# Four-layer conditional residual kernel: weights of two groups gathered, sums and a bias moved from TensorE to ScalarE and VectorE, stores on two queues

### Which function is being tuned?

```python
def reference(x, cond, l1_id, l2_id, sess, seq_len, channels, ...):   # x: [128, 32, 512]
    x = x + einsum('bct,bcd->bdt', x, W0[cond])             # one of 16 32x32 matrices per row
    x = x + lora(x, L1_A[l1_id], L1_B[l1_id])               # rank 16
    g = x @ W_gate.T + lora(...) * 0.5                      # 512 -> 1376
    u = x @ W_up.T + lora(...) * 0.5
    act = silu(g) * u
    x = x + act @ W_down.T + lora(act, ...) * 0.5
    xm = x * (channel < channels)                           # channel mask
    h = gelu(einsum('bct,bch->bht', xm, W_sess[sess]) + b_sess[sess])     # 32 -> 64
    x = x + (einsum('bht,hs->bst', h, W2) + b2) * (t < seq_len)           # 64 -> 32
    return x
```

### What was edited?

Head: W0 of groups 2 and 3 is fetched from DRAM by two indirect gathers (128 rows of 32 numbers each), and VectorE adds the identity to each; groups 0 and 1 are picked by VectorE alone. The index for the gathers of the next layer is computed after these picks. Tail: the sum of the first six chunks for the LATE half is copied to SBUF once by ScalarE and written back to the other PSUM bank by ScalarE, without identity products; b2 is added in place in PSUM by VectorE, without the products with ones; the residual of group 1 goes from VectorE to GpSimd, that of group 2 is shared, columns 0 to 383 GpSimd and 384 to 511 VectorE; the store of group 2 is issued from ScalarE's queue. With the identity and ones products go the tiles and the load that fed them.

```diff
@@ GpSimd
-            pool.wait_ge(d_w0, 16)
-            pool.wait_ge(s_chosen0, 1)
-            for g in POOL_PICK:
-                pick_w0(nc.gpsimd, g).then_inc(s_pick_pool, 1)
             pool.wait_ge(s_idx, 1)
+            for i in range(G - PICKED):
+                gather(w0got[:, i, :], w0r, idx0, i, d_w0got[i])
+            pool.wait_ge(s_idx, 2)
             pool.wait_ge(d_x[0], 16)
             for q in range(Q):
                 gather(aguraw[:, q, :], agu_t, idx2, q, d_agu[q])
...
             residual(0)
+            residual(1)
             pool.wait_ge(s_gl_dve, 2)
-            residual(2)
+            residual(2, slice(0, SPLIT))
@@ ScalarE
-            copy(kept_h[:], xp[:, G - 1, steps_of(LATE)], s_kept_h)
+            copy(kept[:], xp[:, G - 1, steps_of(LATE)], s_kept)
...
             x3_high(2)
+            act.wait_ge(s_kept, 1)
+            act.wait_ge(s_x3f, 1)
+            copy(x3_sums(LATE), kept[:], s_moved)
             x3_high(3)
...
             copy(fo[:, G - 1, steps_of(LATE)], x3whole[:], s_under)
+            act.wait_ge(s_f2, 3)
+            act.wait_ge(s_f2_dve, 1)
+            nc.scalar.dma_start(out[2 * P:3 * P, :], fo[:, 2, :]).then_inc(d_out[0], 16)
@@ VectorE
+            def w0_add(g):
+                dve.wait_ge(d_w0got[g - PICKED], 16)
+                nc.vector.tensor_tensor(w0sel[:, g, :], w0got[:, g - PICKED, :], w0raw[:, :, NA0], ALU.add).then_inc(s_summed, 1)
...
-            indices(idx2, I_C2, Q, I_P2, RK)
+            indices(idx0, I_C0 + PICKED, G - PICKED, I_P0, CH)
...
-            pick_w0(nc.vector, 0).then_inc(s_pick_dve, 1)
+            pick_w0(0).then_inc(s_pick, 1)
             w0_sum(0)
+            pick_w0(1).then_inc(s_pick, 1)
             w0_plus(0)
             w0_sum(1)
-            pick_w0(nc.vector, 2).then_inc(s_pick_dve, 1)
+            indices(idx2, I_C2, Q, I_P2, RK)
             w0_plus(1)
-            w0_sum(2)
-            w0_sum(3)
+            w0_add(2)
+            w0_add(3)
             w0_plus(2)
             w0_plus(3)
...
-            low(kept_l[:], xp[:, G - 1, steps_of(LATE)], kept_h[:], s_kept)
...
+            def add_b2(n):
+                dve.wait_ge(d_small, 32)
+                if n < LATE:
+                    dve.wait_ge(s_under, 1)
+                else:
+                    dve.wait_ge(s_x3whole, 1)
+                nc.vector.tensor_scalar(x3_sums(n), x3_sums(n), b2col[:, 0:1], None, ALU.add).then_inc(s_with_b2, 1)
...
             gelu_high(2)
             gelu_low(2, (0, 1))
-            residual(1)
+            add_b2(G - 1)
+            add_b2(LATE)
             gelu_high(3)
             gelu_low(3, (0, 1))
             bias_and_mask(2)
             lay_over(3)
+            residual(2, slice(SPLIT, T))
             lay_over(LATE)
@@ TensorE
             layer3_b(1)
-            pe.wait_ge(s_x3f, 1)
-            pe.wait_ge(s_identr, 1)
-            for part in (kept_h, kept_l):
-                mm(x3_sums(LATE), identr[:], part[:], part is kept_h, False)
+            pe.wait_ge(s_moved, 1)
             downs_half(LATE, (0,))
...
             layer3_b(2, (0,))
-            bias(G - 1)
             layer3_a_late()
-            bias(LATE)
             layer3_b(2, (1,))
             layer3_b(G - 1)
             layer3_b_late()
```

More of the change, by code:

```diff
@@ L47 @@
 DVE_LOW = (2, 3)
+SPLIT = 3 * T // 4
 WRAW, WRING, BRING, DRAW, DRING, ARING = 3, 2, 3, 3, 5, 6
@@ L50 @@
 ADRAW = 3
-POOL_PICK = (1, 3)
+PICKED = 2
 AW = 32
@@ L61 @@
 I_KIND = I_CD + AS
-NI = I_KIND + NA0
+I_P0 = I_KIND + NA0
+NI = I_P0 + 1
 K_CH, K_AD, K_BLOCK, K_ROWS = 0, 1, 2, 2 + GB
@@ L83, in build_program @@
     w0t = given("w0t", [P, CH * KINDS])
+    w0r = given("w0r", [NA0 * CH, CH])
     b1t = given("b1t", [P, KH * P])
@@ L96, in build_program @@
     b2t = given("b2t", [P, 1])
-    b2r = given("b2r", [P, P])
     out = nc.dram_tensor("out", [NT, T], F32, kind="ExternalOutput").ap()
@@ L130, in build_program @@
         lead = sb("lead", [P, 1], F32)
-        identr = sb("identr", [P, P], R32)
         idt = sb("idt", [P, NI + NK], I32)
+        idx0 = sb("idx0", [P, G - PICKED], I32)
         idx3, idx2, idxd = sb("idx3", [P, 2 * G], I32), sb("idx2", [P, Q], I32), sb("idxd", [P, AS], I32)
@@ L140, in build_program @@
         b2col = sb("b2col", [P, 1], F32)
-        b2row, b2parts, ones = sb("b2row", [P, P], F32), sb("b2parts", [P, P], R32), sb("ones", [P, T // 2], R32)
         w2raw, w2h, w2l = sb("w2raw", [P, 3 * HID], F32), sb("w2h", [P, 3 * HID], R32), sb("w2l", [P, 3 * HID], R32)
@@ L150, in build_program @@
         tmask = place("tmask", [P, G, T], F32)
-        kept_h, kept_l = place("kept_h", [P, T // 2], R32), place("kept_l", [P, T // 2], R32)
+        kept = place("kept", [P, T // 2], F32)
         x3f = place("x3f", [P, G - 1, T], F32)
@@ L179, in build_program @@
         w0raw, w0i = place("w0raw", [P, CH, KINDS], F32), place("w0i", [P, G, P], F32)
-        chosen0, w0sel = place("chosen0", [P, G, KINDS], F32), place("w0sel", [P, G, CH], F32)
+        chosen0, w0sel = place("chosen0", [P, PICKED, KINDS], F32), place("w0sel", [P, G, CH], F32)
+        w0got = place("w0got", [P, G - PICKED, CH], F32)
         at_bt1 = nc.sbuf_base
@@ L195, in build_program @@
         adraw = at(at_act + ADRAW * 2 * NT * 4)("adraw", [P, AS, FC * AW], F32)
-        w0pick = at(at_act + ADRAW * 2 * NT * 4)("w0pick", [P, G, CH, KINDS], F32)
+        w0pick = at(at_act + ADRAW * 2 * NT * 4)("w0pick", [P, PICKED, CH, KINDS], F32)
         assert AS * FC * AW <= (ARING - ADRAW) * 2 * NT
@@ L253, in before @@
             return min(n - 2, 1)
-        d_ids, d_small, d_b2r = sem("d_ids"), sem("d_small"), sem("d_b2r")
+        d_ids, d_small = sem("d_ids"), sem("d_small")
         d_x, d_w0 = sems("d_x", Q), sem("d_w0")
+        d_w0got = sems("d_w0got", G - PICKED)
         d_b1, d_a1 = sem("d_b1"), sem("d_a1")
@@ L261, in build_program @@
         d_out = sems("d_out", 2)
-        s_warm, s_idx, s_cols, s_steps, s_identr = sem("s_warm"), sem("s_idx"), sem("s_cols"), sem("s_steps"), sem("s_identr")
+        s_warm, s_idx, s_cols, s_steps = sem("s_warm"), sem("s_idx"), sem("s_cols"), sem("s_steps")
         s_apart, s_ident = sem("s_apart"), sem("s_ident")
         s_chosen0, s_summed = sem("s_chosen0"), sem("s_summed")
-        s_pick_pool, s_pick_dve = sem("s_pick_pool"), sem("s_pick_dve")
+        s_pick = sem("s_pick")
         s_w0i, s_zero, s_x2f = sem("s_w0i"), sem("s_zero"), sem("s_x2f")
@@ L283, in build_program @@
         s_x3whole, s_w3whole = sem("s_x3whole"), sem("s_w3whole")
-        s_b2h, s_b2l, s_ones, s_under, s_f2_dve = sem("s_b2h"), sem("s_b2l"), sem("s_ones"), sem("s_under"), sem("s_f2_dve")
-        s_kept_h, s_kept = sem("s_kept_h"), sem("s_kept")
+        s_with_b2, s_under, s_f2_dve = sem("s_with_b2"), sem("s_under"), sem("s_f2_dve")
+        s_kept, s_moved = sem("s_kept"), sem("s_moved")
         s_gh, s_gl = sems("s_gh", 2), sems("s_gl", 2)
@@ L347, in b_arrived, with pick_w0 @@
             eng.wait_ge(d_bta if c < FIRST else d_bt0 if c < EARLY else d_bt1, 16 * Q)
-        def pick_w0(engine, g):
-            return engine.tensor_tensor(w0pick[:, g], w0raw[:], chosen0[:, g, :].unsqueeze(1).broadcast_to([P, CH, KINDS]), ALU.mult)
+        def pick_w0(g):
+            return nc.vector.tensor_tensor(w0pick[:, g], w0raw[:], chosen0[:, g, :].unsqueeze(1).broadcast_to([P, CH, KINDS]), ALU.mult)
         block = ctx.enter_context(nc.Block())
@@ L382, in _ @@
                 sp.dma_start(dst[:], src).then_inc(d_small, 16)
-            sp.dma_start(b2row[:], b2r).then_inc(d_b2r, 16)
             for c in range(1, FC):
@@ L387, in _ @@
                 load_wd(c)
-            for n in (0, 1, 3, 2, LATE):
+            for n in (0, 1, 3, LATE):
                 g = PARTS[n][0]
-                sp.wait_ge(*{0: (s_f2, 1), 1: (s_f2_dve, 1), 2: (s_f2, 2)}.get(n, (s_f2_last, n - G + 2)))
+                sp.wait_ge(*{0: (s_f2, 1), 1: (s_f2, 2)}.get(n, (s_f2_last, n - G + 2)))
                 sp.dma_start(out[g * P:(g + 1) * P, steps_of(n)], fo[:, g, steps_of(n)]).then_inc(d_out[g % 2], 16)
@@ L438, in _ @@
                 gather(btraw0[:, q, BA:B0], bt0_t, idx2, q, d_bt0)
-            pool.wait_ge(s_idx, 3)
+            pool.wait_ge(s_idx, 4)
             ad_gathers(0, 2)
@@ L463, in _ @@
                     low(w2l[:], w2raw[:], w2h[:], s_w2l)
[L464 to L469, removed]
             def gelu_low(n):
@@ L477, in gelu_low, with residual @@
                 low(gl[:, g % 2, 1, t], graw[:, g % 2, 1, t], gh[:, g % 2, 1, t], second_low(n)[0])
-            def residual(n):
+            def residual(n, of=slice(0, T)):
                 pool.wait_ge(s_f1, n + 1)
-                nc.gpsimd.tensor_tensor(fo[:, n, :], x3_kept(n), fo[:, n, :], ALU.add).then_inc(s_f2, 1)
+                nc.gpsimd.tensor_tensor(fo[:, n, of], x3_kept(n)[:, of], fo[:, n, of], ALU.add).then_inc(s_f2, 1)
             gelu_low(0)
@@ L591, in _ @@
                 wd_high(c)
```

(41 more changed lines are left out.)

### What did one profiled run look like?

The page is one execution under the profiler, slowest core; times in us unless marked ns, Lnnn a source line. Parts: engine busy times, 40 slices in busy tenths (PEclk is TensorE's granted clock), DMA queues, the critical chain, the costliest instruction groups (busy, mean ns, idle before and its releaser), DMA issues.

```text
span 157.4 us, 2616 instructions; the slowest of 8 cores (156.6 to 157.4 us)
## 1 busy us (share of the span) xinstructions
PE 150.3 (95%) x830; PEld 129.4 (82%) x830; DVE 92.0 (58%) x134; ACT 73.4 (47%) x125; POOL 72.1 (46%) x64
## 2 busy tenths in 40 slices
PE   5889999999999999999999999999999999999991
PEld 4679999888888888888878888888887888888880
DVE  1789437845889938314269973151521284869881
ACT  3034793575417474039983430443423112696560
POOL 3683068648981978750089831333323040025302
PEclk9999999999999999999999999999999999999998
DMA  3949889993959994451006024010000000000113
GB/s 92 286 130 325 202 231 249 282 324 122 256 121 207 293 282 156 104 162 71 0 5 195 0 74 92 4 52 0 0 0 2 4 0 0 0 0 0 71 67 133
DMA packets 6860, 18.09 MB, mean 115 GB/s; under 512 B 1232, under 2 KB 1760, under 8 KB 6592
## 3 DMA queue, kind: packets, MB, share of 16 engines
q1 hardware_dynamic: 5008, 11.52, 25.4%
q0 software_dynamic: 1696, 6.37, 14.5%
q10 hardware_dynamic: 144, 0.04, 0.2%
HBM read 16.88 MB, written 1.05 MB: 114 GB/s over the span
## 4 chain that ended last, share of the span: by engine, by line
PE 74%; issue 6%; DMA 5%; ACT 4%; POOL 4%; DVE 3%; POOLq 1%; ACTq 0%; DVEq 0%
PE turn L928 43%; PE xp L928 21%; PE rank L928 8%; DMA w3raw<-w3t,idx 3%; DMA idt<-ids 2%; POOL w3raw L400 2%; POOL actr L417 2%; ACT w3h L605 2%; ACT bdh L493 1%; PE xp L1018 1%; PE turn L937 1%; DVE w0sel L698 1%; POOLq L101 1%; ACT actr L493 1%; DVE w0pick L350 1%
## 5 line engine op out<-in xcount | busy, mean ns | idle before, releaser
L928 PE MATMUL turn<-xth,wgh 128*128 128x512 f32 (+1 forms) x88 | 34.6, 393 | 0.0
L928 PE MATMUL turn<-xth,wgl 128*128 128x512 f32 (+1 forms) x88 | 34.5, 392 | 0.0
L928 PE MATMUL turn<-xtl,wgh 128*128 128x512 f32 (+1 forms) x88 | 34.3, 390 | 0.0
L417 POOL TENSOR_TENSOR actr<-actf,actr 128x512 fp32r<-128x512 f32 (+1 forms) x11 | 16.5, 1504 | 27.6 <-ACT actr L493 27.6
L928 PE MATMUL xp<-wdh,actr 128*128 128x512 f32 (+3 forms) x98 | 28.2, 371 | 0.4 <-POOL actr L417 0.4
L693 DVE TENSOR_TENSOR actf<-turn,sil 128x512 f32<-128x512 f32 (+1 forms) x11 | 7.6, 688 | 31.7 <-PE turn L928 30.1
L417 POOL TENSOR_TENSOR btl<-btraw,bth 128x512 fp32r<-128x512 f32 (+1 forms) x11 | 15.6, 1418 | 16.7 <-ACT bth L493 16.7
L675 DVE TENSOR_TENSOR wgl<-wgraw,wgh 128x1024 fp32r<-128x1024 f32 (+1 forms) x11 | 16.2, 1469 | 8.4 <-ACT wgh L493 8.2
L521 ACT ACTIVATE sil<-turn 128x512 f32<-128x512 f32 (+1 forms) x11 | 6.6, 596 | 29.8 <-PE turn L928 29.8
L928 PEld LDWEIGHTS xp<-wdh,actr 128*128 128x128 f32 (+1 forms) x98 | 17.3, 189 | 3.3 <-issue 0.5
L928 PEld LDWEIGHTS turn<-xtl,wgh 128*128 128x128 f32 (+1 forms) x88 | 16.3, 185 | 3.8
(11 more groups left out here) (155 smaller groups left out, 277.4 us busy)
## 6 DMA issues: line engine op xcount, KB each, us to landing
wgraw<-wgu_t SPq DMA_DIRECT2D x10, 512.0 KB
wdraw<-wd_t SPq DMA_DIRECT2D x10, 256.0 KB
xraw<-x SPq DMA_DIRECT2D x2, 512.0 KB, 6.0
out<-fo SPq DMA_DIRECT2D x3, 256.0 KB, 2.0
wgraw<-wgu_t SPq DMA_DIRECT2D x1, 384.0 KB
w0raw<-w0t SPq DMA_DIRECT2D x1, 272.0 KB, 3.5
b1raw<-b1t SPq DMA_DIRECT2D x1, 256.0 KB
a1raw<-a1t SPq DMA_DIRECT2D x1, 256.0 KB
```

The lines of the kernel that those rows point to most:

```text
L417: nc.gpsimd.tensor_tensor(dst, src, f(high), ALU.subtract).then_inc(s, 1)
L928: return nc.tensor.matmul(dst, stat, mov, start=start, stop=stop, skip_group_check=True)
```

### How long did it take before?

| | before |
|---|---|
| time, median of 3 | 159.29 us |
| profiled execution, its own time | 159.05 us |
| its span, slowest core | 157.4 us |
| spans of the 8 cores | 156.6 to 157.4 us |
| PE busy | 150.3 us (95%) |
| DVE, ACT, POOL busy | 92.0, 73.4, 72.1 us |
| granted clock of TensorE | 0.995 to 1.0 of full |
| stores of 256 KB, issue to landing (median) | 2.0 us |

### What was predicted before the run?

The prediction took TensorE as the bound, busy for 95% of the span, so time counts in head and tail: 159.3 - 0.2 (head) - 0.7 (tail) = 158.4 us, with 157.6 to 159.4 us in 8 of 10 cases.

### Faster or slower?

The edit cost 1.2% of the run time.

The change makes the kernel slower: 161.63 us median (161.31 to 161.96, 4 runs) against 159.44 us (159.15 to 159.87, 4 runs), a ratio of 1.0121 with a 95% interval of 1.0088 to 1.0154. All eight cores are longer: 158.0 to 160.4 us of span, where they were 156.6 to 157.4.

A forecast was written before the change was run, and what follows sets the result against it.

The forecast's parts named there:

- The gathers land in time: Head, third group's matmuls: with gathers landed they start right behind the second group's; at most 0.33 us gained, 0.2 counted.
- The price of late gathers: Head, the case against: gathered weights come some 1.2 us later than now; less the tail's 0.7, 159.8 us, not faster.
- late case: Head: five microseconds from issues at 5.0 and 6.2 us bring the second gather to 11.3 us, weights to 11.8.
- The index for the next gathers costs nothing: Head: the index is computed later, but GpSimd only took it up at 8.44 us, so nothing is lost.
- Products removed: Tail: two bias and two identity products, about 0.45 us of TensorE; part returns as VectorE waits, 0.2 us gain counted.
- The two adds of b2 cost what was said: Tail: two VectorE adds on 256 columns, some 0.4 us each, stand ahead of the last rounding.
- The shared residual and the second queue: Tail, group 2: three quarters of GpSimd's sum, 0.96 us, and two queues let the last store leave 0.5 us earlier.

### Why was the prediction wrong?

The forecast was 158.4 us, 0.2 us gained in the head and 0.7 us in the tail; measured were 161.63 us against 159.44 us. The main cause is the head: two small gathers now stand between TensorE and its third group of products, and they land late. Of the 3.70 us that the profiled core became longer, 3.29 us lie ahead of its first gate product.

**The gathers land in time (0.2 us to gain): wrong, and the main cause.** The head of the change alone made the kernel 1.45% slower (162.56 us against 160.47 us on the same chip, interval 0.9 to 2.0%). The kernel before with all four groups picked by VectorE, without GpSimd and without gathers, ran at its own time (ratio 1.0002, interval 0.9958 to 1.0046). After the change VectorE had the gathered weights at 10.5 to 11.7 us, and TensorE waited 1.4 to 2.8 us ahead of the third group, against 0.3 to 0.6 us on seven cores before. In the core profiled after, the second gather was used 3.7 us after its issue had ended (2.3 to 3.8 us on the eight cores); with 512 KB of other loads held back it took 1.6 us (1.3 to 2.2 us). So the delay is made by sharing the DMA engines with those loads. The Trainium skill, "DMA: Bandwidth & Descriptors", section "Queues, rings and completion order", says that each DMA engine goes round robin between the queues that have work, a packet at a time. By that rule the packets of a small gather would wait their turn between those of the large loads; the two landings, 3.7 and 1.6 us, agree. The data were on chip already, and a pick takes VectorE 0.72 us and a sum 0.72 us, so that all four groups were ready in time without any gather.

**The price of late gathers (named as the way to lose, 1.2 us in the head): the right mechanism, too small.** Its late case had the third group's weights at 11.8 us, and its products began at 11.2 to 12.3 us. That it came so near was in part luck: the second gather's issue began at 6.7 to 7.8 us and not at 6.2 us, and its use came 3.3 to 4.8 us later and not five, a figure taken from a larger gather. But the first gate product came 1.9 us later by the median of the cores (27.78 against 25.86 us) and 3.3 us on core 0. On the three cores where nothing but this wait was new it was 1.1 to 1.9 us. On core 0 half was the wait (the third group began 1.68 us later) and half (1.61 us) a thing the forecast did not have: after 2.76 us of idle time TensorE ran its 16 products at half the clock, 3.63 us in place of 2.02. Core 7 lost some 1.1 us in that way. On cores 1, 2 and 3 TensorE waited another 0.7 to 1.4 us, for ScalarE's rounding of the second half of x (before: 0.4 us, on one core). With the tail of the change alone, and so without gathers, one core had 1.16 us of the same wait; no run ties it to the gathers, and its cause stays open.

The time is that of the slowest core, and the three longest, cores 0, 1 and 7 (160.4, 160.0 and 159.7 us), are the two with the fallen clock and the one with the longest second wait: the worst core counts, not the middle one. From the first gate product on nothing is won back: on core 0 it is 119.78 us to the third group's hidden products, as before (119.80).

**The index for the next gathers costs nothing: right.** That gather was issued at 8.6 to 9.7 us on the eight cores, where it was 8.3 to 9.4 us, as GpSimd now waits for the index; but no wait of TensorE in the head hangs on it.

**Products removed, 0.45 us of TensorE, of which 0.2 to keep: wrong.** The identity products filled time in which TensorE otherwise stands idle: from the product ahead of them to the third group's hidden products it is 0.86 us with them and without. The two adds of b2 cost what was said, 0.44 us each. But the forecast overlooked that group 1's residual, moved to GpSimd, now runs beside a rounding on VectorE that TensorE waits for, and stretches it from 0.43 to 1.45 us; the product that needs its result starts 4.10 us after the third group's hidden products in place of 3.67 us. With the tail of the change alone the last stage, from the third group's hidden products to the end of the span, was 11.2 to 11.4 us (10.9 to 11.2 before) and the kernel 0.5% slower (interval 0.1 to 0.9%). With that residual cut to 32 columns it was 10.8 to 11.0 us and the rounding 0.43 us.

**The shared residual and the second queue, 0.5 us: mostly wrong.** VectorE's 128 columns were counted as if for nothing. They take 1.04 us beside GpSimd's 0.99 us (512 columns took 0.68 us with GpSimd idle), and stand ahead of the last overlay, which then ends 1.92 us after TensorE's last group of products begins, where it was 1.58 us. From there to the end of the span it is 2.8 us in place of 3.1 us, so the second queue brings some 0.3 us and the split takes as much. The two were not run apart.

The head's 1.45% and the tail's 0.5% add to more than the 1.2% of the whole; the intervals cover that, and the slowest core is not the same one each time. What the late landing costs the whole kernel without the drop in clock was not settled: the run in which nothing waited for the gathers met another delay, and only single cores show it, with the 1.1 to 1.9 us above.

### What carries over to other kernels?

Ask of every transfer that a head waits for what else is in the queues at that moment, and take its landing from a gather under the same load, not from the best case; a table that is already on chip can be cheaper to pick from than to fetch from. Before moving work to GpSimd, look at what VectorE does in that stretch: a free GpSimd is not free if a VectorE instruction on the critical path runs beside it. Count removed products only where TensorE would not wait there anyway.

### What did the runs show of the hardware?

In some pairs of instructions VectorE waits for GpSimd to end. A rounding copy of 512 columns from SBUF to SBUF took 0.43 us alone and 1.45 us beside GpSimd's sum, and a sum of 128 columns with two SBUF inputs 1.04 us beside GpSimd's 0.99; each ended 0.15 to 0.3 us after GpSimd. With GpSimd's instruction cut from 1.29 to 0.25 us the copy took 0.43 us. A subtraction of 1024 columns from SBUF took 1.22 us alone and 2.81 us when GpSimd's 1.29 us began 0.44 us into it, 0.3 us more than the two together. The mask, with one input from PSUM, was not touched: it took 0.75 us for group 1 beside GpSimd's residual of group 0, and 0.75 us for group 0 with GpSimd idle. The Trainium skill, "GPSIMD Engine Reference", section "1. Specifications", says that GpSimd shares its SBUF interfaces with VectorE and that they contend when the VectorE instruction has two SBUF inputs or runs in a two-port mode. The sum and the subtraction, with two SBUF inputs each, agree with it; for the copy, which has one, no view here shows in which mode it ran.

On all eight cores after the change a gather started 0.8 to 0.9 us after the index it waited for. On core 0 the first index was ready at 4.48 us and GpSimd began at 5.36 us; the next was ready at 7.78 us and GpSimd began at 8.62 us. VectorE ran a pick in most of the first gap and stood idle from 8.11 us in the second, so a hold-up by VectorE's work is not shown. Issuing one small gather took GpSimd 0.94 to 1.15 us.

The length of an idle time in the head did not alone decide on TensorE's clock. After the change it stayed at 1.00 behind 1.4 to 2.1 us. Behind 2.3 us it fell on core 7 after the change and stayed on core 0 of the kernel with only the head changed. It fell on one core behind a wait of 1.88 us for x, in the kernel with only the tail changed and a residual cut to 32 columns, and stayed over the next products behind 2.7 and 2.8 us on two cores of the kernel in which nothing waited for the gathers.
